# One merged sweep of an edge convolution: lookups without own waits, placing per 28 columns, weights spread by ScalarE

**Trace summary.** The page is one execution under the profiler, slowest core; times in us unless marked ns, Lnnn a source line. Parts: engine busy times, 40 slices in busy tenths (PEclk is TensorE's granted clock), DMA queues, the critical chain, the costliest instruction groups (busy, mean ns, idle before and its releaser), DMA issues. The chain is left out here.

```text
span 11213.5 us, 88978 instructions
## 1 busy us (share of the span) xinstructions
PE 3535.2 (32%) x19867; PEld 2321.3 (21%) x19923; DVE 5721.3 (51%) x8659; ACT 2542.0 (23%) x3794; POOL 5901.7 (53%) x6000
## 2 busy tenths in 40 slices
PE   4444101664344343432222300010001100037787
PEld 3333101342111111322222300010000100034544
DVE  6444585445566666477777522232223788861101
ACT  0222253442232332211111111111111244420000
POOL 1777576003566666545555577767777667730000
PEclk8555555886555555555555555555555555558898
DMA  7000022897999999444444211111111233318898
GB/s 311 3 3 3 32 103 69 346 389 302 355 365 360 366 370 366 161 120 125 132 126 132 61 38 36 37 35 37 37 34 37 65 103 102 99 64 312 334 410 355
DMA packets 582790, 1887.74 MB, mean 168 GB/s; under 512 B 253627, under 2 KB 315490, under 8 KB 552065
## 3 DMA queue, kind: packets, MB, share of 16 engines
q0 software_dynamic: 305264, 762.32, 22.6%
q1 hardware_dynamic: 234592, 722.30, 16.6%
q10 hardware_dynamic: 42784, 401.43, 8.6%
HBM read 1170.21 MB, written 715.38 MB: 168 GB/s over the span
## 5 line engine op out<-in xcount | busy, mean ns | idle before, releaser
L2184 POOL DMA_INDIRECT ring<-tab_gat,at x2352 | 2241.4, 953 | 808.6 <-issue 716.4
L735 POOL DMA_INDIRECT ring<-z_stn,at x784 | 765.5, 976 | 1306.4 <-POOLq L742 753.2
L1885 POOL DMA_INDIRECT ring<-z_conv,at x784 | 780.3, 995 | 747.0 <-POOLq L1883 516.7
L1558 PE MATMUL pair_acc<-pair_x_w,pair_cell 32*112 32x384 f32 (+1 forms) x1120 | 780.6, 879 | 1148.2 <-PEq L1555 1148.2
L580 POOL DMA_INDIRECT sorted<-rows,at x784 | 797.5, 1017 | 466.0 <-POOLq L578 233.2
L2763 PE MATMUL acc<-spot,ones 128*128 128x128 f32 x6 | 2.3, 487 | 3226.1 <-PEq L2754 3226.1
L1305 PE MATMUL acc<-tile,parts 128*96 128x448 f16 (+1 forms) x3430 | 727.1, 361 | 253.3 <-DVE parts L1229 139.1
L2295 DVE COPY peak<-peak 128x6 f32<-128x6 f32 x112 | 20.9, 186 | 1400.7 <-DVEq L2294 1400.7
L2763 PEld LDWEIGHTS acc<-spot,ones 128*128 128x128 f32 x6 | 1.5, 312 | 3226.8 <-issue 3226.8
L1558 PEld LDWEIGHTS pair_acc<-pair_x_w,pair_cell 32*112 32x112 f32 x1120 | 318.1, 296 | 1609.6 <-issue 1603.1
L2331 DVE TENSOR_TENSOR_SCAN sums<-decay,sums 128x1176 f32<-128x1176 f32 (+1 forms) x112 | 517.3, 4619 | 30.8 <-DVEq L2329 30.8
(11 more groups left out here) (545 smaller groups left out, 10331.6 us busy)
## 6 DMA issues: line engine op xcount, KB each, us to landing
tile<-adj SPq DMA_DIRECT2D x490, 784.0 KB, 21.4
z_stn<-block ACTq DMA_DIRECT2D x98, 2400.0 KB, 14.7
z_conv<-pair_block ACTq DMA_DIRECT2D x224, 700.0 KB, 7.6
run_gat<-out_rows SPq DMA_DIRECT2D x56, 1596.0 KB
adj<-zero SPq DMA_DIRECT2D x49, 1568.0 KB, 39.5
run_basis<-out_rows SPq DMA_DIRECT2D x28, 1750.0 KB
ring<-tab_gat,at POOLq DMA_INDIRECT x2352
run_gat<-out_rows SPq DMA_DIRECT2D x56, 672.0 KB
```

Source lines behind the costliest of these rows:

```text
L735: g.indirect_dma_start(out=view(bufs[b], k), out_offset=None, in_=table, in_offset=bass.IndirectOffsetOnAxis(ap=at[n][b][:, k:k + 1], axis ...
L1558: last = pe.matmul(self.acc[g][0:self.nodes, n, 0:(hi - lo) * self.fo], self.cell[:, :], cols, start=True, stop=True)
L1885: g.indirect_dma_start(out=ring[b][:, k, :, :, :].rearrange("p u s o -> p (u s o)"), out_offset=None, in_=z, in_offset=bass.IndirectOffset ...
L2184: g.indirect_dma_start(out=ring[b][:, k, :], out_offset=None, in_=tab_gat, in_offset=bass.IndirectOffsetOnAxis(ap=at[b][:, k:k + 1], axis= ...
```

**Starting point.**

| | before |
|---|---|
| runs, us (three) | 11187.04, 11194.58, 11214.57 |
| median, us | 11194.58 |
| profiled execution: time, span, us | 11215.2, 11213.5 |
| VectorE busy in the span | 5721.3 us (51%) |
| GpSimd busy in the span | 5901.7 us (53%) |
| TensorE, ScalarE busy in the span | 3535.2 us (32%), 2542.0 us (23%) |
| gathers of this sweep: first and last start | 4794.4 us, 6274.5 us |
| first weighing instruction of this sweep | 4827.0 us |

**Task.**

```python
new_pseudo = jnp.clip(pseudo + t[col] - t[row], 0.0, 1.0)     # t: [N, 3]
basis2, idx2 = spline_basis(new_pseudo)                       # 8 weights, 8 rows of 5**3 per edge
z = jnp.einsum('ni,kio->nko', x, W).reshape(N * K, Fout)
msg = jnp.einsum('es,eso->eo', basis2, z[col[:, None] * K + idx2])
out = jax.ops.segment_sum(msg, row, num_segments=N)
deg = jax.ops.segment_sum(jnp.ones_like(msg[:, 0]), row, num_segments=N)
```

**Change tried.** Placing works on 28 columns at once (`GR`), once per loop step, and its steps stand between the weighing steps of both chunks, each waiting on a semaphore of its own (`place_step`). A pick and `make` carry the signal to TensorE themselves. ScalarE spreads the weights into two PSUM tiles. Lookups run three steps ahead, placing two; the last three loop steps are unrolled and look nothing up. Two copies of the inputs fall away. Some semaphores elsewhere share a name. The core of the diff:

```diff
-            steps = J // ch // 2
-            JX = J + (AHEAD + 1) * ch
+            GR = 2 * ch
+            steps = J // GR
+            JX = J + GR
...
+                prod = sb(st, "prod", [P, GR, D3, NT])
+                moved = sb(st, "moved", [P, GR, D3])
...
-                banks = ps(st, "corner_banks", [P, -(-(used + ch * 8) // 512) * 512])
+                banks = ps(st, "corner_banks", [P, -(-(used + 2 * ch * 8) // 512) * 512])
                 near = banks[:, 0:used].rearrange("p (j n s o) -> p j n s o", n=2, s=2, o=fo)
-                wgt8 = banks[:, used:used + ch * 8].rearrange("p (j s) -> p j s", s=8)
+                wgt8 = [banks[:, used + b * ch * 8:used + (b + 1) * ch * 8].rearrange("p (j s) -> p j s", s=8) for b in range(2)]
...
-                    for n in range(AHEAD):
-                        chunk(n % 2)
                     with pe.Fori(0, steps):
                         for b in range(2):
-                            chunk((b + AHEAD) % 2)
-                    pe.wait_ge(sem("hot_made"), 1)
-                    pe.sem_inc(sem("hot_made"), -1)
+                            chunk(b)
+                    pe.wait_ge(sem("hot_made"), 2)
+                    pe.sem_inc(sem("hot_made"), -2)
...
                     def stage(b, col):
-                        a.wait_ge(sem("cells_ready"), 1)
-                        a.sem_inc(sem("cells_ready"), -1)
+                        if b == 0:
+                            a.wait_ge(sem("cells_ready"), 1)
+                            a.sem_inc(sem("cells_ready"), -1)
                         a.copy(at[b][:, :], cells[:, bass.ds(col, ch)]).then_inc(act_step, 1)
                         a.wait_ge(act_step, 1)
                         a.sem_inc(act_step, -1)
                         a.sem_inc(sem(f"indices_staged{b}"), 1)
+
+                    def spread_weights(b, col):
+                        a.copy(wgt8[b], w8[:, bass.ds(col, ch), :]).then_inc(act_step, 1)
+                        a.wait_ge(act_step, 1)
+                        a.sem_inc(act_step, -1)
+                        a.sem_inc(sem("weights_ready"), 1)
 
                     def spread_keep(col):
                         a.copy(decay[:, :, 1:ch], keep[:, bass.ds(col + 1, ch - 1)].unsqueeze(1).to_broadcast([P, fo, ch - 1])).then_inc(act_step, 1)
@@ -1968,12 +1973,15 @@
                         a.sem_inc(act_step, -1)
                         a.sem_inc(sem("decay_ready"), 1)
 
-                    def chunk(b, ahead, following):
-                        take_rows()
+                    def chunk(b, looks, ahead, following):
+                        if looks:
+                            take_rows()
                         a.wait_ge(sem(f"ring_free{b}"), 1)
                         a.sem_inc(sem(f"ring_free{b}"), -1)
                         if ahead is not None:
                             stage(b, ahead)
+                        if following is not None:
+                            spread_weights(1 - b, following)
...
+                    for n in range(AHEAD):
+                        take_rows()
+                        take_rows()
+                        if n == 0:
+                            stage(0, 0)
+                            stage(1, ch)
+                            spread_weights(0, 0)
...
+                    with a.Fori(0, steps - AHEAD) as it:
                         for b in range(2):
-                            chunk(b, it * (2 * ch) + (2 + b) * ch, it * (2 * ch) + (1 + b) * ch)
+                            chunk(b, True, it * GR + (2 + b) * ch, it * GR + (1 + b) * ch)
+                    for n in range(steps - AHEAD, steps):
+                        for b in range(2):
+                            more = n + 1 < steps
+                            chunk(b, False, n * GR + (2 + b) * ch if more else None, n * GR + (1 + b) * ch if more or b == 0 else None)
...
 
+                    def placing(ins):
+                        ins.then_inc(sem("place_step"), 1)
+
+                    def placed():
+                        v.wait_ge(sem("place_step"), 1)
+                        v.sem_inc(sem("place_step"), -1)
+
                     def make(parity, col):
                         v.tensor_tensor(hot_lo[parity][:, :, :], short[:, bass.ds(col, ch)].unsqueeze(1).to_broadcast([P, P, ch]),
                                         number[:, :, :], ALU.is_equal)
-                        step(v.tensor_tensor(hot_hi[parity][:, :, :], digits[:, bass.ds(col, ch)].unsqueeze(2).to_broadcast([P, ch, NT]),
-                                             iota[:, 0:NT].unsqueeze(1).to_broadcast([P, ch, NT]), ALU.is_equal))
-                        v.sem_inc(sem("hot_made"), 1)
...
+                    def pick(b, u):
...
+                        return v.tensor_tensor(prod[:, b * ch + lo:b * ch + hi, :, :], looked(b, u).rearrange("p j (d t) -> p j d t", d=D3),
+                                        hot_hi[b][:, lo:hi, :].unsqueeze(2).to_broadcast([P, hi - lo, D3, NT]), ALU.mult)
+
+                    def pick_on(b, u):
+                        pick(b, u).then_inc(sem("found_free"), 1)
+
+                    def place_sum():
+                        placing(v.tensor_reduce(moved[:, :, :], prod[:, :, :, :], AXX, ALU.add))
+
+                    def place_add(col):
+                        placed()
+                        placing(v.tensor_tensor(moved[:, :, :], moved[:, :, :], pseudo[:, bass.ds(col, GR), :], ALU.add))
+
...
+                    def looks_of(group):
+                        for b in range(2):
+                            make(1 - b, group * GR + (b + 1) * ch)
+                            for u in range(len(units) - 1):
+                                pick_on(b, u)
+                            step(pick(b, len(units) - 1))
+                            v.sem_inc(sem("found_free"), 1)
...
+                    def chunk(it, b, looks, places):
+                        col = it * GR + b * ch
+                        look_col = it * GR + AHEAD * GR
+                        place_col = it * GR + (AHEAD - 1) * GR
+                        v.wait_ge(c[b].sem, it * per + (per + g_base[b]))
+                        v.sem_inc(dve_step, 1)
+                        v.wait_ge(dve_step, 1)
+                        v.sem_inc(dve_step, -1)
+                        v.wait_ge(sem(f"sums_taken{b}"), 1)
+                        v.sem_inc(sem(f"sums_taken{b}"), -1)
+                        v.wait_ge(sem("weights_ready"), 1)
+                        v.sem_inc(sem("weights_ready"), -1)
+                        pair = [ring[b][:, :, u, :, :] for u in (0, 1, KD, KD + 1)]
+                        acc = [near[:, :, n, :, :] for n in range(2)]
+                        if places and b == 0:
+                            place_sum()
+                        for n in range(4):
+                            wgt = wgt8[b][:, :, 2 * n:2 * n + 2].unsqueeze(3).to_broadcast([P, ch, 2, fo])
+                            last = v.tensor_tensor(acc[n] if n < 2 else pair[n], pair[n], wgt, ALU.mult)
+                        last.then_inc(dve_step, 1)
+                        if places:
+                            if b == 0:
+                                place_add(place_col)
+                            else:
+                                place_share(0)
+                        if looks:
+                            pick_on(b, 0)
+                        v.wait_ge(dve_step, 1)
+                        v.sem_inc(dve_step, -1)
+                        v.tensor_tensor(acc[0], acc[0], pair[2], ALU.add)
+                        v.tensor_tensor(pair[3], acc[1], pair[3], ALU.add).then_inc(dve_step, 1)
+                        if places:
+                            if b == 0:
+                                place_sub(place_col)
+                            else:
+                                place_two()
+                        if looks:
+                            pick_on(b, 1)
+                        v.wait_ge(dve_step, 1)
+                        v.sem_inc(dve_step, -1)
+                        v.tensor_tensor(acc[0][:, :, 0, :], acc[0][:, :, 0, :], pair[3][:, :, 0, :], ALU.add)
+                        v.tensor_tensor(pair[3][:, :, 1, :], acc[0][:, :, 1, :], pair[3][:, :, 1, :], ALU.add).then_inc(dve_step, 1)
+                        if places:
+                            if b == 0:
+                                place_clip()
+                            else:
+                                place_weights(place_col)
+                        if looks:
+                            pick_on(b, 2)
+                        v.wait_ge(dve_step, 1)
+                        v.sem_inc(dve_step, -1)
+                        step(v.tensor_tensor(sums[b][:, :, :].rearrange("p f j -> p j f"), acc[0][:, :, 0, :], pair[3][:, :, 1, :], ALU.add))
+                        v.sem_inc(sem(f"ring_free{b}"), 1)
```

(199 more changed lines are left out.)

3 lines of the change are left out of this document (removed).

**Outcome.** The edit saved 3.4% of the run time.

| | before | after |
|---|---|---|
| median of the runs, us | 11190.81 (8 runs, 11169.61 to 11214.57) | 10809.98 (8 runs, 10797.0 to 10842.53) |
| ratio, 95% interval | | 0.9659 (0.9645 to 0.9673) |
| VectorE, GpSimd busy in the span, us | 5721.3, 5901.7 | 5524.3, 5933.3 |
| the changed sweep, first memset to the copy of the degrees, us | 4764.01 to 6322.74: 1558.7 | 4730.21 to 5896.19: 1166.0 |

The two profiled executions differ by 420 us: the sweep accounts for 393, what follows it took 7 us longer, and what precedes it, where only names of semaphores changed, ended 34 us earlier in this execution (the runs of before alone spread over 45 us).

The account below looks back on a forecast made before the run. The prediction took VectorE to bound the sweep before and after; 300 us saved on fifty chunks and 51 on the last six, less 30 for the start, gave about -320 us: 10,875 us, between 10,810 and 10,970.

Parts of the forecast that it names:

- VectorE bounds the sweep of before, and its idle time is no wait for others: Sweep before the change: a chunk took 26.5 us, VectorE busy 19.9 and idle 6.7, mostly short gaps after steps awaiting their own end.
- The gaps close, with 2 us a chunk left over: VectorE in the sweep: most gaps close as placing steps or picks run meanwhile; 2 us stays for head and remaining waits.
- VectorE's busy time falls from 19.9 to 18.5 us a chunk: Sweep: weight copy to ScalarE takes off 0.28 us a chunk, small placing steps run half as often 1.1 us.
- 20.5 us a chunk, above GpSimd's 17.9, so VectorE still binds: Sweep after the change: 18.5 us busy plus 2.0 left idle; GpSimd issues a chunk's 14 gathers in 17.9 us.
- Fifty chunks save 300 us, the last six 51, the start costs 30: Whole sweep: fifty chunks save 6.0 us each, six without lookups fall to about 18 us, deeper start costs one chunk.
- The strongest way to slower, waits already met still stopping the queue: VectorE's queue: gaps stay 6.7 us, picks wait for TensorE 5 us a chunk; about 11,400 us; slower by over 0.3%: 0.03.

**Why the forecast had the way right and the size too small.**

**The main cause.** The sweep was bound by VectorE, and about 6.7 us of each 26.5 us chunk were idle, 0.9 of it at the chunk's head and nearly all the rest in gaps after instructions that waited for their own end. In groups of before (5600 to 6000 us; L2010 is the wait for the own end) the gaps are 0.24 us each, and GpSimd waits for VectorE:

```profile
L2103 DVE TENSOR_TENSOR corner_banks<-corner_banks,ring 128x896 f32<-128x896 f32 x15 | 16.5, 1099 | 3.6 <-DVEq L2010 3.6
L2106 DVE TENSOR_TENSOR corner_banks<-corner_banks,ring 128x448 f32<-128x448 f32 x15 | 9.5, 632 | 3.6 <-DVEq L2010 3.6
...
L1885 POOL DMA_INDIRECT ring<-z_conv,at x211 | 210.0, 995 | 191.9 <-POOLq L1883 129.3 <-issue 62.6
```

The change fills nearly every such wait with a placing step or a pick. With all these waits put back and everything else left as changed, the kernel took 11024.07 us instead of 10809.98: 214 of the 381 us return. With the smaller count of instructions undone instead (placing in 14 columns again, the weights copied by VectorE) it took 10816.84 us: 7 us, less than the runs spread. The two do not add up, and need not: while VectorE sets the pace, the rest of the change is worth what lies between 11195.66 and 11024.07, 172 us; once the gaps are closed, the instructions that it saves fall into the time that VectorE waits for gathers anyway.

**VectorE bounds the sweep of before, and its idle time is no wait for others: right.** The changed kernel with its waits back shows the gaps again, 0.15 to 0.26 us each in the stretch read, and a steady step of 47.48 us for two chunks.

**The gaps close, with 2 us a chunk left over: right in kind, too careful.** The gaps other than the wait for gathers are 0.55 us a chunk in after.

**VectorE's busy time falls from 19.9 to 18.5 us a chunk: mis-sized.** It fell to 16.65. The forecast counted the weight copy and the halved placing steps by the lengths of their records. But the records of neighbours overlap where nothing is waited for: two additions of 1.09 and 1.08 us start 1.00 us apart. So each wait that is filled gives back about 0.1 us beyond its visible gap, and a chunk has 26 instructions (531 in 20.4 chunks). By the lengths of its records a chunk of after takes 19.0 us (mean of 16 steps), near the forecast's 18.5; about 2.3 of them lie under a neighbour. The Trainium skill, Perfetto Trace Analysis, DVE / Act Engine Instruction, says that a record ends when the write has been acknowledged, while the next instruction may begin to read as soon as the one ahead has finished executing; the trace agrees, with starts 0.09 us ahead of the recorded end.

**20.5 us a chunk, above GpSimd's 17.9, so VectorE still binds: this is the step that failed.** VectorE needs 17.4 us a chunk (39.4 us a step less 4.6 us of waiting, halved), less than even the 17.9 put down for GpSimd, and the loop runs at 19.7: the gathers set its pace. They do so by the round trip of the first buffer, which the forecast did not work out: VectorE frees that buffer 14.3 us after the head of a step, the first gather into it starts 1.6 us later, fourteen gathers take 20.1 and VectorE goes on 3.4 us after the last, 39.4 us on the mean of 17 steps, in each of which GpSimd waits for the buffer. With the reduction taken off the way to its freeing the kernel took 10764.94 us: the step fell by 1.9 us to 37.5, and GpSimd, which then hardly ever waited for a buffer, set it by its issue. With two of fourteen gathers left out the kernel took 10692.18 us, and VectorE's wait at the head of a step went from 4.6 to 0.55 us. GpSimd's 17.9 us was also too low for the new loop: a gather takes 1.03 us and its issue 0.31, 18.7 us a chunk, and with the wait for the first buffer, some 1.8 us a step (18.0 us in 10 steps), that makes nearly the 19.7.

**Fifty chunks save 300 us, the last six 51, the start costs 30.** From the two traces, cut at the heads of chunks: the fifty take 984.2 us where as many of before take 1336.4 (26.7 each), 352 us saved; the last six and the end take 102.9 us for 159.8, 57 saved; the start up to the first chunk takes 71.8 us for 52.4, 19 more; the preparation ahead of it 3 less. Sum: 393 us for this pair of executions, 72 more than the forecast's terms. Of these, 52 belong to the fifty chunks: 41 because they ran at 19.7 us and not 20.5, by the step that failed, and 11 because a chunk of before took 26.7 us over the whole stretch and not 26.5. The start gives 11, the last six 6, the preparation 3.

**The strongest way to slower, waits already met still stopping the queue, did not come.** Two waits that are met cost nothing visible between a weighing addition, a placing step and the pick behind it (L2176, L2076, L2039): in after they start 1.00 and 0.18 us after one another, with no gap. The Trainium skill, VectorE: DVE Perf Modes, The DRAIN you can't avoid, says that a semaphore after each operation costs nothing extra; its section Rules for kernel authors says that the number of operations should be lowered, not the number of semaphores. For a signal, or a wait met earlier, the trace agrees. For a wait on the instruction just ahead it does not: such waits cost 214 us with the count unchanged, and the higher count cost 7. Here the measurement decides.

What was not separated: the waits of picks, of placing and of weighing steps were put back together, and what the rest of the change is worth while VectorE sets the pace (172 us) was not taken apart.

**What to carry to other kernels.**

A wait of an engine on its own last instruction costs the gap in the trace and the overlap that the record hides; look for independent small steps of the same engine to put in between, before cutting their number. Before the engine that sets the pace is sped up, work out the next engine's pace with its stretched instructions, and the round trip of each buffer that the two share: here VectorE went to 17.4 us a chunk, and the gathers, put at 17.9, held the loop at 19.7 by the first buffer's round trip. And an instruction that fills idle time is best placed where the new bound does not have to wait for it: moving one reduction gave 45 us more.

**What the runs showed of the hardware.**

A gather of GpSimd takes 0.95 us, but 1.85 us where it starts beside VectorE's `hot_lo` and `hot_hi`: it started at 5314.71 us and ended at 5316.56, when they did (5316.52). The one before it took 1.56 us and ended at 5314.40, with the copy of the tail (5314.41). The weighing instructions, which read one operand from PSUM, stretch no gather so (0.95 to 0.99 us beside them). The Trainium skill, SBUF — State Buffer, SBUF: two separate sides, describes an exclusive lock of a port pair that VectorE and GpSimd share, held for a whole instruction, which VectorE takes in a 2-port mode or with two SBUF inputs, the latter only against a GpSimd instruction that reads SBUF. The trace agrees for `hot_lo` and `hot_hi`, which read two SBUF inputs. It does not for every overlap: the same copy of the tail lay wholly beside a gather (5273.97 us, 0.18 us long; the gather from 5273.64, 0.95 us long), and neither was stretched. No run here separates the lock from other causes.

A small VectorE step, the comparison that counts cells, took 0.230 us on 84 elements a partition in the kernel after and 0.203 us on 42 in the kernel before: twice the elements added 0.027 us, so by these two most of its length does not depend on their number.
